# Routed feed-forward tiles made of two 128-row halves, each half with an expert of its own

**Profiler page.** The page is one execution under the profiler, slowest core; times in us unless marked ns, Lnnn a source line. Parts: engine busy times, 40 slices in busy tenths (PEclk is TensorE's granted clock), DMA queues, the critical chain, the costliest instruction groups (busy, mean ns, idle before and its releaser), DMA issues.

```text
span 526.0 us, 13187 instructions
## 1 busy us (share of the span) xinstructions
PE 384.1 (73%) x4235; PEld 355.2 (68%) x4235; DVE 408.6 (78%) x1092; ACT 318.3 (61%) x407; POOL 279.0 (53%) x291
## 2 busy tenths in 40 slices
PE   8880079999999980799568986689999999930000
PEld 7360069999899980698568986589999899920000
DVE  5899839889979988938995558588766588975987
ACT  3648648888788863531616814888888788832000
POOL 6277778850277705774000777587600677327760
PEclk9565589999999997799957999599999999985555
DMA  8955844663387621111000111345643657413230
GB/s 293 373 144 139 303 121 116 142 138 98 95 163 152 137 68 55 50 50 38 0 2 1 42 51 56 81 106 151 153 103 82 150 139 154 113 54 127 73 89 22
DMA packets 96738, 58.18 MB, mean 111 GB/s; under 512 B 63266, under 2 KB 87842, under 8 KB 96162
## 3 DMA queue, kind: packets, MB, share of 16 engines
q1 hardware_dynamic: 88484, 40.55, 28.9%
q0 software_dynamic: 8192, 16.79, 12.3%
HBM read 16.38 MB, written 28.87 MB: 86 GB/s over the span
## 4 chain that ended last, share of the span: by engine, by line
PE 55%; DVE 28%; issue 5%; DMA 5%; ACT 4%; POOL 2%; SPq 0%; DVEq 0%; ACTq 0%
PE z_ps L884 7%; PE y_ps L901 7%; PE y_ps L903 7%; PE z_ps L885 7%; PE y_ps L905 7%; PE z_ps L886 7%; DVE st L1115 3%; POOL stage L555 2%; DVE xn L1465 1%; DMA slot_y<-tile_y 1%; PE y_ps L844 1%; PE z_ps L797 1%; DVE resid L1519 1%; DVE resid L1454 1%; DVE xn L1446 1%
## 5 line engine op out<-in xcount | busy, mean ns | idle before, releaser
L555 POOL DMA_INDIRECT stage<-slot_y,slots x128 | 131.9, 1031 | 129.4 <-issue 72.5
L539 POOL DMA_INDIRECT slot_x<-halves,slots x128 | 139.2, 1087 | 101.1 <-DVE halves L1186 63.3
L674 ACT ACTIVATE hid<-z_ps,scales 128x1024 f32<-128x1024 f32 x92 | 102.5, 1114 | 41.4 <-PE z_ps L886 37.2
L1339 DVE SCALAR_TENSOR_TENSOR split_buf<-hid,scales,split_buf 128x1024 f16<-128x1024 f32 x46 | 59.2, 1288 | 29.2 <-ACT split_buf L678 28.6
L1339 DVE SCALAR_TENSOR_TENSOR turned<-hid,scales,turned 128x1024 f16<-128x1024 f32 x46 | 59.2, 1287 | 26.2 <-ACT turned L678 25.4
L901 PE MATMUL y_ps<-W2T,split_buf 128*128 x368 | 64.2, 219 | 3.1 <-DVE tile_y L1348 1.8
L901 PE MATMUL y_ps<-W2T,turned 128*128 x368 | 64.2, 219 | 3.0 <-DVE tile_y L1348 1.6
L905 PE MATMUL y_ps<-W2T,turned 128*128 x368 | 64.0, 219 | 0.0
L905 PE MATMUL y_ps<-W2T,split_buf 128*128 x368 | 64.0, 219 | 0.0
L903 PE MATMUL y_ps<-W2T,split_buf 128*128 x368 | 64.0, 219 | 0.0
L903 PE MATMUL y_ps<-W2T,turned 128*128 x368 | 64.0, 219 | 0.0
(11 more groups left out here) (274 smaller groups left out, 981.3 us busy)
## 6 DMA issues: line engine op xcount, KB each, us to landing
slot_y<-tile_y SPq DMA_DIRECT2D x92, 128.0 KB
slot_x<-tile_y SPq DMA_DIRECT2D x2, 2816.0 KB, 10.2
resid<-in_x SPq DMA_DIRECT2D x8, 256.0 KB, 9.6
stage<-in_W1T SPq DMA_DIRECT2D x1, 2048.0 KB, 13.9
stage<-in_W2T SPq DMA_DIRECT2D x1, 2048.0 KB, 17.6
slot_x<-halves,slots POOLq DMA_INDIRECT x128
stage<-slot_y,slots POOLq DMA_INDIRECT x128, 2.6
vec<-in_vectors SPq DMA_DIRECT2D x1, 1024.0 KB, 10.8
```

What stands on the lines that cost most here:

```text
L539: pool.indirect_dma_start(out=slot_x[g], in_=halves[:, g, j, :], in_offset=None, out_offset=bass.IndirectOffsetOnAxis(ap=slots[:, g, k, j: ...
L555: pool.indirect_dma_start(out=stage[:, g, k, j, :], out_offset=None, in_=slot_y[g], in_offset=bass.IndirectOffsetOnAxis(ap=slots[:, g, k, ...
L674: nc.scalar.activation(hid[:, half], z_ps[half][:, :, :], ACT.Gelu, scale=INV1).then_inc(gelu_done, 1)
L1339: nc.vector.scalar_tensor_tensor(hid_lo[tile.slot], hid[:, half], SH, hid_hi[tile.slot], ALU.mult, ALU.subtract).then_inc(h_ready, 1)
```

**Timings so far.**

- time, median of 3 runs: 527.39 us (525.22 to 527.8)
- the profiled execution's own time: 527.71 us, span 526.0 us
- PE busy: 384.1 us (73%), 4235 matmuls
- PEld (weight loads) busy: 355.2 us (68%)
- DVE busy: 408.6 us (78%)
- ACT busy: 318.3 us (61%)
- POOL busy: 279.0 us (53%)
- mean granted TensorE clock: 0.849

**Computes.**

```python
def ffn(x):                       # x: 4096 tokens x 128; E = 8 experts, hidden 512
    logits = x @ Wr.T + br
    topk_vals, topk_idx = top_k(logits, 2)
    topk_w = softmax(topk_vals)
    out = 0
    for e in range(8):
        cw = sum(topk_w * (topk_idx == e), axis=-1)
        y = gelu(x @ W1[e].T + b1[e]) @ W2[e].T + b2[e]
        out = out + cw[:, None] * y
    return layernorm(out + x) * ln_w + ln_b

x = x + 0.5 * ffn(layernorm(x))
x = x + mixer(layernorm(x))       # three-tap convolution, gated scan over 16 states, projection
x = x + 0.5 * ffn(layernorm(x))
```

**Change tried.** The rows of an expert are padded to a multiple of 128. There are 39 halves a run, taken two to a tile: 20 tiles, the last with one half. Each half has its own expert, for the first product, the second product and the second bias. The first product was 12 matmuls of 256 columns a tile and is now 24 of 128; the second stays at 24 of 128, ordered by half. The weights lie in eight tensors of equal stride, with the high and the low slice of an expert side by side; the owners in memory are already multiplied by 128, four are loaded for two tiles, and the addresses of a pair of chunks are lowered together ahead of their matmuls. VectorE adds the bias in two instructions a tile. Building of the mixer's matrices, the shares and the collecting of gathered rows take other places in the shorter run.

```diff
-ROUND_TO_TILE = 1.5 * 2.0 ** 23 * TILE
+ROUND_TO_HALF = 1.5 * 2.0 ** 23 * P
 RING = 4
 LAG = 2
-DIGIT = 3
-TILES = 2 * TOKENS // TILE + EXPERTS - 1
-WORD_TILES = 8
-WORDS = -(-TILES // WORD_TILES)
-DIGITS = WORDS * WORD_TILES
-assert EXPERTS == 2 ** DIGIT and DIGIT * WORD_TILES <= 24
+HALVES = 2 * TOKENS // P + EXPERTS - 1
+TILES = -(-HALVES // 2)
+LOADED = 4
+assert 2 * TILES % LOADED == 0
...
-        W1T = sb("W1T", [P, 2, EXPERTS, HIDDEN], F16)
-        W2T = sb("W2T", [P, 2, EXPERTS, FC, D], F16)
+        W1 = [sb(f"W1_{c}", [P, EXPERTS, 2, P], F16) for c in range(FC)]
+        W2 = [sb(f"W2_{c}", [P, EXPERTS, 2, D], F16) for c in range(FC)]
...
-        def tile_experts(eng, r, i):
-            word = eng.value_load(owners[0:1, r % GROUPS, i // WORD_TILES:i // WORD_TILES + 1])
-            return [(word >> (DIGIT * k)) & (EXPERTS - 1) for k in range(WORD_TILES)]
-        def run_pair(eng, first, step, start_run):
-            owned = []
-            for m in range(GROUPS * TILES):
-                r, i = first + m // TILES, m % TILES
-                if i == 0:
-                    start_run(r)
-                if i % WORD_TILES == 0:
-                    owned += tile_experts(eng, r, i)[0:min(WORD_TILES, TILES - i)]
-                n = first * TILES + m
-                before = (tile_at(n - LAG), owned[m - LAG]) if m >= LAG else None
-                step(r, i, tile_at(n), owned[m], before)
-            return [(tile_at(first * TILES + m), owned[m]) for m in range(GROUPS * TILES - LAG, GROUPS * TILES)]
+        def halves_of(i):
+            return min(2, HALVES - 2 * i)
+        def load_experts(engine, r, i):
+            at = slice(2 * i, 2 * i + LOADED)
+            values = nc.values_load_multi_w_load_instructions(
+                owners[0:1, r % GROUPS, at], engines=[engine], min_val=0,
+                max_val=(EXPERTS - 1) * D, skip_runtime_bounds_check_because="the owners are clamped to the experts")[1]
+            return [list(values[k:k + 2]) for k in range(0, LOADED, 2)]
...
-                sp.dma_start(slot_y[r % GROUPS][i * TILE:(i + 1) * TILE, :].rearrange("(a p) d -> p a d", p=P),
-                             tile_y[:, tile.half]).then_inc(tile_out[tile.half], 16)
+                count = halves_of(i)
+                sp.dma_start(slot_y[r % GROUPS][i * TILE:i * TILE + count * P, :].rearrange("(a p) d -> p a d", p=P),
+                             tile_y[:, tile.half, 0:count]).then_inc(tile_out[tile.half], 16)
...
-                nc.scalar.activation(hid[:, half], z_ps[half][:, :, :], ACT.Gelu, scale=INV1).then_inc(gelu_done, 1)
...
+                nc.scalar.activation(hid[:, half, :, rows], z_ps[half][:, :, rows], ACT.Gelu, scale=INV1).then_inc(gelu_done, 1)
...
-            w1_flat = W1T[:, :, :, :].rearrange("p k e f -> p (k e f)")
-            w2_flat = W2T[:, :, :, :, :].rearrange("p k e c h -> p (k e c h)")
-            def hidden(tile, e):
+            w1_flat = [w[:, :, :, :].rearrange("p e k f -> p (e k f)") for w in W1]
+            w2_flat = [w[:, :, :, :].rearrange("p e k h -> p (e k h)") for w in W2]
+            def weights_at(flat, e, chunks, stationary):
+                found = [(flat[c][:, bass.ds(e * 2, P)], flat[c][:, bass.ds(e * 2 + P, P)]) for c in chunks]
+                for k in range(2):
+                    for pair in found:
+                        pe.lower_ap(pair[k], for_matmul_weights=stationary)
+                return list(zip(chunks, found))
+            CHUNK_PAIRS = [(c, c + 1) for c in range(0, FC, 2)]
+            def hidden(tile, experts):
                 n, half = tile.n, tile.half
-                pe.wait_ge(tile_in[tile.slot], tile.slot_laps * 16 + 16)
-                if n >= 2:
-                    pe.wait_ge(gelu_done, n - 1)
                 x_hi, x_lo = tile_x[tile.slot][:, 0, :], tile_x[tile.slot][:, 1, :]
-                for c in range(FC):
-                    z = z_ps[half][:, c, :]
-                    w_hi = w1_flat[:, bass.ds(e * HIDDEN + c * P, P)]
-                    w_lo = w1_flat[:, bass.ds(e * HIDDEN + (EXPERTS * HIDDEN + c * P), P)]
-                    nc.tensor.matmul(z, w_hi, x_hi, start=True, stop=False)
-                    nc.tensor.matmul(z, w_hi, x_lo, start=False, stop=False)
-                    ins = nc.tensor.matmul(z, w_lo, x_hi, start=False, stop=True)
+                for s, e in enumerate(experts):
+                    at = slice(s * P, (s + 1) * P)
+                    for chunks in CHUNK_PAIRS:
+                        weights = weights_at(w1_flat, e, chunks, True)
+                        if s == 0 and chunks[0] == 0:
+                            pe.wait_ge(tile_in[tile.slot], tile.slot_laps * 16 + 16)
+                            if n >= 2:
+                                pe.wait_ge(gelu_done, n - 1)
+                        for c, (w_hi, w_lo) in weights:
+                            z = z_ps[half][:, c, at]
+                            nc.tensor.matmul(z, w_hi, x_hi[:, at], start=True, stop=False)
+                            nc.tensor.matmul(z, w_hi, x_lo[:, at], start=False, stop=False)
+                            ins = nc.tensor.matmul(z, w_lo, x_hi[:, at], start=False, stop=True)
                 ins.then_inc(z_ready, 1)
-            def result(tile, e):
+            def result(tile, experts):
                 n, half = tile.n, tile.half
-                if n >= 2:
-                    pe.wait_ge(y_taken, n - 1)
-                pe.wait_ge(h_ready, n + 1)
-                for c in range(FC):
-                    w_hi = w2_flat[:, bass.ds(e * (FC * D) + c * D, D)]
-                    w_lo = w2_flat[:, bass.ds(e * (FC * D) + (EXPERTS * FC * D + c * D), D)]
-                    for s in range(2):
-                        y = y_ps[half][:, s * D:(s + 1) * D]
-                        at = slice(s * P, (s + 1) * P)
-                        nc.tensor.matmul(y, hid_hi[tile.slot][:, c, at], w_hi, start=(c == 0 and s == 0), stop=False,
-                                         skip_group_check=True)
-                        nc.tensor.matmul(y, hid_hi[tile.slot][:, c, at], w_lo, start=False, stop=False,
-                                         skip_group_check=True)
-                        ins = nc.tensor.matmul(y, hid_lo[tile.slot][:, c, at], w_hi, start=False, stop=(c == FC - 1),
-                                               skip_group_check=True)
+                for s, e in enumerate(experts):
+                    y = y_ps[half][:, s * D:(s + 1) * D]
+                    at = slice(s * P, (s + 1) * P)
+                    for chunks in CHUNK_PAIRS:
+                        weights = weights_at(w2_flat, e, chunks, False)
+                        if s == 0 and chunks[0] == 0:
+                            if n >= 2:
+                                pe.wait_ge(y_taken, n - 1)
+                            pe.wait_ge(h_ready, n + 1)
+                        for c, (w_hi, w_lo) in weights:
+                            nc.tensor.matmul(y, hid_hi[tile.slot][:, c, at], w_hi, start=(c == 0), stop=False)
+                            nc.tensor.matmul(y, hid_hi[tile.slot][:, c, at], w_lo, start=False, stop=False)
+                            ins = nc.tensor.matmul(y, hid_lo[tile.slot][:, c, at], w_hi, start=False, stop=(c == FC - 1))
                 ins.then_inc(y_ready, 1)
-            def step(r, i, tile, e, before):
-                hidden(tile, e)
-                if before is not None:
-                    result(*before)
-            def start_run(r):
-                pe.wait_ge(owner_ready, r + 1)
             def tiles(first):
-                for tile, e in run_pair(pe, first, step, start_run):
-                    result(tile, e)
+                owned = []
+                for m in range(GROUPS * TILES):
+                    r, i = first + m // TILES, m % TILES
+                    if i == 0:
+                        pe.wait_ge(owner_ready, r + 1)
+                    if 2 * i % LOADED == 0:
+                        owned += load_experts(mybir.EngineType.PE, r, i)
+                    owned[m] = owned[m][0:halves_of(i)]
+                    hidden(tile_at(first * TILES + m), owned[m])
+                    if m >= LAG:
+                        result(tile_at(first * TILES + m - LAG), owned[m - LAG])
+                for m in range(GROUPS * TILES - LAG, GROUPS * TILES):
+                    result(tile_at(first * TILES + m), owned[m])
...
-                shape = [1, DIGITS, EXPERTS]
-                settle(nc.vector.tensor_tensor(past, ends[0:1, :].unsqueeze(1).to_broadcast(shape),
-                                               tile_start[:, :].unsqueeze(2).to_broadcast(shape), ALU.is_le))
-                settle(nc.vector.tensor_reduce(owner_f[:, :], past, X_AXIS, ALU.add))
-                settle(nc.vector.tensor_scalar(owner_f[:, :], owner_f[:, :], float(EXPERTS - 1), None, ALU.min))
-                digit = lambda k: owner_f[:, k:DIGITS:WORD_TILES]
```

(127 more changed lines are left out.)

29 lines of the change are left out of this document (12 added, 17 removed).

**Outcome.** Run time went down by 5.5%.

The changed kernel takes 497.48 us (median of 4 runs, 496.35 to 499.95) where the kernel before takes 527.19 us (median of 4, 525.22 to 527.8). The ratio is 0.9449, with a 95% interval of 0.9404 to 0.9493: 29.7 us less. The profiled execution took 496.96 us.

The account below looks back on a forecast made before the run. TensorE was taken to set the pace in the four runs of tiles. From 527.19 us, 35 us less for fewer tiles, with 3 to 6 us back for VectorE and 2 us for the sequencer, gave 500 us, between 488 and 517.

Parts of the forecast that it names:

- 35 us less for the four runs: In the tiles: 19.5 tiles of 2.68 us a run instead of 23 of 2.65, over four runs, save 35 us.
- VectorE was to cost 3 to 6 us: In run 0 and run 1: doubled bias instruction and side work in fewer tiles let VectorE set the pace, costing 3 to 6 us.
- The share of 18.9 of 20 us: VectorE's busy time in a run 0 window, 18.90 of 20 us, from which it was expected to set the pace.
- TensorE's sequencer was put at twice the addresses: In each tile: 32 weight addresses at 46 ns, 1.47 us, plus half a 0.31 us owner load; 2 us allowed.
- The opposing case: Sequencer work and issue of 96 loads and matmuls exceed 2.68 us; tiles take 3.3 us, about 541 us; slower given 0.08.
- the pairing of the addresses: On TensorE's sequencer: if pairing makes the 32 weight addresses a tile cheaper, they stay hidden; no size given.
- everything outside them to be unchanged: Outside the tiles: the start of run 0, the mixer and the last gathers stay as they are.
- 6.5 us off by other terms: Losses set against the tiles' gain: VectorE's 3 to 6 us over run 0 and run 1 and the sequencer's 2 us.

Follow-up runs that it names:

- run 1: Second of the kernel's four runs of tiles, not an experiment; the tiles of run 0 and run 1 took 112.26 us, before 127.27.
- run 3: Last of the kernel's four runs of tiles, not an experiment; the tiles of run 2 and run 3 took 110.29 us, before 128.62.
- run 0: First of the kernel's four runs of tiles, not an experiment; its first tile comes 70.10 us after the start, before 70.47.
- run 2: Third of the kernel's four runs of tiles, not an experiment; the mixer's stretch ahead of it took 141.73 us, before 139.58.

**Why the prediction was right, and where its terms were off.**

The forecast was 500 us, between 488 and 517, and faster; the kernel took 497.48 us, against 527.19 before.

The main cause is the number of rows that are computed. Padding each expert to 128 instead of 256 rows takes 3.5 tiles out of each of four runs, and TensorE set the pace of the tiles before and after. With the new form of tile but 46 halves a run, as many rows as before, the kernel took 536.7 us; with 39 halves 497.5. The forecast took a matmul of 128 columns at 0.056 us, a tile of 48 of them at 2.68 us, and 35 us less for the four runs. The step between tiles is 2.68 us in the trace, and the two stretches of tiles are 15.01 and 18.33 us shorter, 33.3 together.

These 33.3 us hold losses and gains that the count of tiles does not have. At the ends of runs 1 and 3 the half tile saves less than its work, since TensorE then waits for the last results in any case: from the start of the last tile but one to the last matmul it is 9.52 and 9.53 us, which is 0.6 and 0.4 us less than the 10.12 and 9.92 of the kernel before, where half a tile less is 1.3 us of work. Against that the filling at the beginnings of runs 0 and 2 takes 2.0 us less together (10.18 and 9.64 us for the first four steps, from 10.22 and 11.59). Some 0.7 us of that come from the moment at which the granted clock rose: 0.6 us lost in run 0, at 0.61 where it was 0.96, and 1.3 won in run 2, at 0.99 where it was 0.50. That part is luck.

VectorE was to cost 3 to 6 us in runs 0 and 1, because its bias instruction is doubled, at 0.15 us more a tile, and its side work falls into fewer tiles. The place was right: where run 0 ends, two steps take 1.24 us more than their twins in runs 2 and 3. The size was not. With three steps of 2.78 to 2.83 us in run 1 it is 1.6 us, about half of the low bound, and with one bias instruction a tile the two steps fell by 0.53 us and the three to 2.68 to 2.77. The two instructions take 0.60 us where one took 0.48, 0.12 us more. The share of 18.9 of 20 us by which the term was sized is an average; that the two tiles of lag between the products took up most of the rest is likely, but was not tried.

TensorE's sequencer was put at twice the addresses, 32 operations of 46 ns, 1.47 us a tile, with 2 us of loss allowed. This step was wrong twice. The kernel has ten operations a full tile and not 32, since one serves several addresses, and the steady steps show no loss. And the price of an operation was too low: with every address lowered by itself, 32 operations a tile (most of them 32 ns long, the others 46), a tile took 4.28 us and the kernel 606.7 us, 1.6 us more a tile for 22 added operations, or 0.073 us each if one costs the same in both forms. The opposing case, in which issue exceeds TensorE's pace, had been put at 541 us. It was a real danger at 606.7 us, 79 us above the kernel before, and what kept it away is the pairing of the addresses, which the forecast named only as a possibility. The Trainium skill ("Advanced Engine Details and Errata", section "Sequencer Loop") says that the sequencer pushes engine instructions into a queue and executes control instructions in microcode, and that other engine instructions can be read and queued meanwhile. If the address operations are such control instructions, they were not hidden in that kernel: a group of three matmuls with two of them in between took 0.23 us, where the matmuls' own pace is 0.17. What the price of an operation consists of is not shown.

Not foreseen was a loss behind the tiles. The forecast held everything outside them to be unchanged, but the last collecting step and its measurement no longer fall into the tiles and stand behind them, and the collecting step stands ahead of the last two results. The next work begins 2.0 us later behind run 1 and 1.2 us later behind run 3, counted from the last matmul. With the last two results taken ahead of the collecting step the delay behind run 3 fell from 4.9 to 3.9 us, a wait of 1.18 us for a store appeared, behind run 1 it rose from 3.08 to 3.64 us, and the time stayed (498.75 us). So the delay is shown, and behind run 3 the order as its cause, but it is not shown that another order saves time.

In sum, the tiles gave 33.3 us and the start 0.4, and the mixer's stretch and the end took back 2.2 and 0.8, which is the 30.8 us of the spans. The forecast took 35 us for the tiles and 6.5 us off by other terms and, rounded up, came out 2.5 us high. That it came so near is partly luck: VectorE and the sequencer cost some 5 us less than forecast, and 3 us behind the tiles were not in it.

**What to carry to other kernels.**

When groups are padded to a tile size, a tile of two halves with an owner each halves the padding at the same tile size, and if TensorE sets the pace the gain is the rows saved, provided that narrow matmuls run at the pace of their columns. Count the register operations that stand in the instruction stream rather than the addresses in the source, and price one by what a step grows when one is added, not by its own length in the trace: here lowering the addresses of two chunks together, which left 10 operations a tile in place of 32, was worth 109 us (606.7 against 497.5). When one stage gets shorter, look at what was placed by counting its steps, since such work falls into fewer tiles or behind them.

**What the runs showed of the hardware that was not expected.**

With every weight address computed by itself, TensorE's sequencer was the limit, and 22 register operations more made a tile 1.6 us longer, 0.073 us for each. The trace gives each of them a length of 32 to 46 ns. The figure is an estimate that takes the ten operations of the other form to cost as much each.

A load of four 4-byte owners took 0.33 to 0.34 us in the median when the second group's owners lay 160 or 192 bytes behind the first's. When they lay 184 bytes behind, the loads of the first group still took 0.33 to 0.34 us and those of the second 1.00 us, up to 1.36. The kernels with 46 halves took 536.7 (192 bytes) and 545.6 us (184), and the longer steps stood in the two runs that read the second group. These two kernels differ also in the type and length of a small table that lies ahead of the owners and in how it is used, so the distance alone was not isolated. The Trainium skill states 16-byte cachelines in SBUF ("Advanced Engine Details and Errata", section "SBUF Cachelines"). 184 is not a multiple of 16, and 160 and 192 are; that the crossing of such a line is the reason was not tried. The Trainium skill's page "DMA: Bandwidth & Descriptors" (section "Latency and other measured facts") gives a floor of about 600 ns for `tensor_load`; the trace of the changed kernel has 328 ns at the least for its TENSOR_LOAD of owners, and the measurement decides.

A stream of 128-column float16 matmuls, each with a weight load of its own, ran at 0.0558 us from start to start for whole tiles. The Trainium skill ("TensorE: Matmul & The Clock Gate", section "Back-to-back issue gap") gives about 81 ns for such pairs; here the measurement decides.
